# Two counting bursts of 64 rows a tile instead of four of 32, in a recommender kernel

## What was changed

A tile's 128 rows are counted in two bursts of 64 rows (six steps each) instead of four of 32 (three steps each), at high parts 15 and 31; tile 0 keeps four bursts of 32 and tile 1 has 64, 32 and 32. The counts have four banks instead of three; to make room, the last 113 classes of the second layer go to the unused half of an `acc` bank, so that the output addition is two instructions and the first layer of tile t+2 also waits for tile t's output. From tile 2 on the one-hot rows are made in two blocks of 64. The ids of tile 1 are loaded on ScalarE's queue, and GpSimd no longer waits for `lows_first` before it cuts them. The fillers before tile 0's last burst are 5 instead of 8. In the last tiles the transpose comes after 20 high parts instead of 26.

```diff
-COUNT_SLOTS = 3
-STEPS = [(burst + lo, burst + hi) for burst in range(0, TILE, 32) for lo, hi in ((0, 11), (11, 22), (22, 32))]
+COUNT_SLOTS = 4
+SHORT_STEPS, LONG_STEPS = [0, 11, 22, 32], [0, 11, 22, 33, 44, 54, 64]
...
+EARLY_BURSTS = [burst_from(row, SHORT_STEPS) for row in range(0, TILE, 32)]
+SECOND_BURSTS = [burst_from(0, LONG_STEPS), burst_from(64, SHORT_STEPS), burst_from(96, SHORT_STEPS)]
+BURSTS = [burst_from(row, LONG_STEPS) for row in (0, 64)]
-BLOCKS = [(0, 64), (64, 96), (96, 128)]
+SECOND_BLOCKS = [(0, 64), (64, 96), (96, 128)]
+BLOCKS = [(0, 64), (64, 128)]
-HI_BEFORE = [19, 26, 30, 34]
+HI_BEFORE = [15, 31]
-KEEP_WARM = 8
+KEEP_WARM = [8, 8, 5]
...
-        fin = ctx.enter_context(nc.psum_tensor("fin", [P, 2 * BANK], f32))
+        fin = ctx.enter_context(nc.psum_tensor("fin", [P, BANK], f32))
+        def products_psum(t, part):
+            lo, hi = BANKS_OF_CLASSES[part]
+            return fin[:, lo:hi] if part == 0 else acc[:, t % 2 * BANK + D:t % 2 * BANK + D + hi - lo]
...
-        pieces = [(0, 2 * TILE), (2 * TILE, BATCH)]
+        pieces = [(0, TILE), (2 * TILE, BATCH)]
...
-            pool.wait_ge(lows_first, 1)
...
-                nc.vector.tensor_tensor(y[:, t % 2, :], fin[:, 0:CLASSES], b2_s[:, :], ALU.add)\
-                    .then_inc(y_ready, 1)
+                for part, (lo, hi) in enumerate(BANKS_OF_CLASSES):
+                    last = nc.vector.tensor_tensor(y[:, t % 2, lo:hi], products_psum(t, part), b2_s[:, lo:hi], ALU.add)
+                last.then_inc(y_ready, 1)
...
-            act.wait_ge(ids_landed[0], 16)
+            nc.scalar.dma_start(ids_i[:, rows_of(1)], ids[:, rows_of(1)]).then_inc(ids_of_tile_1_landed, 16)
+            act.wait_ge(ids_of_tile_1_landed, 16)
...
-                    if burst == 1 and t + 3 < TILES:
+                    if burst == 0 and t + 3 < TILES:
                         widen_tile(t + 3)
...
-                    if t * COUNT_STEPS + step >= COUNT_SLOTS:
-                        pe.wait_ge(bits_ready, t * COUNT_STEPS + step - COUNT_SLOTS + 1)
+                    step = steps_until(t, lo) - 1
+                    if step >= COUNT_SLOTS:
+                        pe.wait_ge(bits_ready, step - COUNT_SLOTS + 1)
...
                     if t >= 2:
                         pe.wait_ge(h_ready, t - 1)
+                        pe.wait_ge(y_ready, t - 1)
...
             count(1, 0)
             first_tile(9)
+            first_tile(5)
             count(1, 1)
-            first_tile(5)
-            count(1, 2)
             first_tile(6)
             first_tile(7)
-            count(1, 3)
+            count(1, 2)
...
-            first_layer(t + 1, 0, HI_BEFORE[1])
+            first_layer(t + 1, 0, HI // 2)
             transpose_h(t)
-            first_layer(t + 1, HI_BEFORE[1], HI)
+            first_layer(t + 1, HI // 2, HI)
```

More of the change, by code:

```diff
@@ L18, with burst_from @@
 LAST_PIECES = ((CUT, CLASSES), (0, CUT // 2), (CUT // 2, CUT))
-COUNT_SLOTS = 3
-STEPS = [(burst + lo, burst + hi) for burst in range(0, TILE, 32) for lo, hi in ((0, 11), (11, 22), (22, 32))]
-COUNT_STEPS = len(STEPS)
-BURSTS = COUNT_STEPS // COUNT_SLOTS
+COUNT_SLOTS = 4
+SHORT_STEPS, LONG_STEPS = [0, 11, 22, 32], [0, 11, 22, 33, 44, 54, 64]
+def burst_from(row, ends):
+    return [(row + lo, row + hi) for lo, hi in zip(ends, ends[1:])]
+EARLY_BURSTS = [burst_from(row, SHORT_STEPS) for row in range(0, TILE, 32)]
+SECOND_BURSTS = [burst_from(0, LONG_STEPS), burst_from(64, SHORT_STEPS), burst_from(96, SHORT_STEPS)]
+BURSTS = [burst_from(row, LONG_STEPS) for row in (0, 64)]
 FIRST_BLOCKS = [(0, 32), (32, 64), (64, 96), (96, 118), (118, 128)]
-BLOCKS = [(0, 64), (64, 96), (96, 128)]
+SECOND_BLOCKS = [(0, 64), (64, 96), (96, 128)]
+BLOCKS = [(0, 64), (64, 128)]
 CHUNKS = 10
@@ L36, with bursts_of, steps_of, steps_until @@
 LEFT_TILES = range(1, TILES - 1)
-HI_BEFORE = [19, 26, 30, 34]
+HI_BEFORE = [15, 31]
 WARM_UP = 14
-KEEP_WARM = 8
-assert len(HI_BEFORE) == BURSTS and TILES % 2 == 0
+KEEP_WARM = [8, 8, 5]
+assert len(HI_BEFORE) == len(BURSTS) and TILES % 2 == 0
 assert LEFT == 8 and CHUNK_HI * CHUNKS == HI and 11 * HI <= BANK
 def blocks_of(t):
-    return FIRST_BLOCKS if t == 0 else BLOCKS
+    return (FIRST_BLOCKS, SECOND_BLOCKS)[t] if t < 2 else BLOCKS
+def bursts_of(t):
+    return (EARLY_BURSTS, SECOND_BURSTS)[t] if t < 2 else BURSTS
+def steps_of(t):
+    return [step for burst in bursts_of(t) for step in burst]
+def steps_until(t, row=TILE - 1):
+    earlier = sum(len(steps_of(u)) for u in range(t))
+    return earlier + 1 + [lo <= row < hi for lo, hi in steps_of(t)].index(True)
 def blocks_until(t, row):
@@ L110, in recommender @@
         ids_landed = [sem(f"ids_landed{n}") for n in range(2)]
+        ids_of_tile_1_landed = sem("ids_of_tile_1_landed")
         small_landed = sem("small_landed")
@@ L173, in turn_left_bits @@
             def turn_left_bits(t):
-                sp.wait_ge(bits_ready, (t + 1) * COUNT_STEPS)
+                sp.wait_ge(bits_ready, steps_until(t))
                 sp.dma_start(left_dram[:, :], bits[0:LEFT, t % 2, HI - 1, :].bitcast(f32)).then_inc(left_stored, 16)
@@ L282, in one_hot @@
                         dve.wait_ge(digits_ready, t)
-                    dve.wait_ge(counted, (t - 1) * COUNT_STEPS + hi // 32 * COUNT_SLOTS)
+                    dve.wait_ge(counted, steps_until(t - 1, hi - 1))
                 rows = slice(t * TILE + lo, t * TILE + hi)
@@ L341, in _ @@
                     one_hot(t + 2, 1)
-                    one_hot(t + 2, 2)
                     finish(t)
@@ L369, in split_high, with to_bits @@
                     .then_inc(w_high_ready, 1)
[L371 to L374, removed]
+            def to_bits(t, lo, hi):
+                act.wait_ge(counted, steps_until(t, lo))
+                if lo == 0 and t >= 2:
                     act.wait_ge(acc_ready, t - 1)
@@ L379, in to_bits @@
                     bits[:, t % 2, :, lo:hi],
-                    counts[:, step % COUNT_SLOTS, 0:(hi - lo) * HI].rearrange("p (b k) -> p k b", k=HI),
+                    counts[:, (steps_until(t, lo) - 1) % COUNT_SLOTS, 0:(hi - lo) * HI].rearrange("p (b k) -> p k b", k=HI),
                     ACT.Sign).then_inc(bits_ready, 1)
@@ L399, in burst_to_bits @@
             def burst_to_bits(t, burst):
-                for step in range(burst * COUNT_SLOTS, (burst + 1) * COUNT_SLOTS):
-                    to_bits(t, step)
+                for lo, hi in bursts_of(t)[burst]:
+                    to_bits(t, lo, hi)
             def load_left(n):
@@ L429, in _ @@
             widen_tile(2)
+            load_left(6)
             burst_to_bits(1, 2)
-            load_left(6)
-            burst_to_bits(1, 3)
             act.wait_ge(small_landed, 3 * 16)
@@ L435, in _ @@
                 take_high(t)
-                for burst in range(BURSTS):
+                for burst in range(len(BURSTS)):
                     if t + 2 < TILES:
@@ L450, in count @@
                 made = 0
-                for step in range(burst * COUNT_SLOTS, (burst + 1) * COUNT_SLOTS):
-                    if blocks_until(t, STEPS[step][1] - 1) > made:
-                        made = blocks_until(t, STEPS[step][1] - 1)
+                for lo, hi in bursts_of(t)[burst]:
+                    if blocks_until(t, hi - 1) > made:
+                        made = blocks_until(t, hi - 1)
                         pe.wait_ge(hot_ready, made)
-                    if t * COUNT_STEPS + step >= COUNT_SLOTS:
-                        pe.wait_ge(bits_ready, t * COUNT_STEPS + step - COUNT_SLOTS + 1)
-                    lo, hi = STEPS[step]
+                    step = steps_until(t, lo) - 1
+                    if step >= COUNT_SLOTS:
+                        pe.wait_ge(bits_ready, step - COUNT_SLOTS + 1)
                     for r in range(lo, hi):
@@ L470, in first_layer @@
                 if lo == 0:
-                    pe.wait_ge(bits_ready, (t + 1) * COUNT_STEPS)
+                    pe.wait_ge(bits_ready, steps_until(t))
                     if t >= 2:
                         pe.wait_ge(h_ready, t - 1)
+                        pe.wait_ge(y_ready, t - 1)
                 end = HI - 1 if t in LEFT_TILES else HI
@@ L509, in products @@
                 lo, hi = BANKS_OF_CLASSES[part]
-                return nc.tensor.matmul(fin[:, lo:hi], hT[:, t % 2, c, :], w2_s[:, c, lo:hi],
+                return nc.tensor.matmul(products_psum(t, part), hT[:, t % 2, c, :], w2_s[:, c, lo:hi],
                                         start=(c == 0), stop=(c == D_HALVES - 1))
@@ L528, in _ @@
             keep_warm(WARM_UP)
-            for burst in range(BURSTS):
+            for burst in range(len(EARLY_BURSTS)):
                 count(0, burst)
-                if burst < BURSTS - 1:
-                    keep_warm(KEEP_WARM)
-            pe.wait_ge(bits_ready, COUNT_STEPS)
+                if burst < len(EARLY_BURSTS) - 1:
+                    keep_warm(KEEP_WARM[burst])
+            pe.wait_ge(bits_ready, steps_until(0))
```

## The computation

```
B, M, N, D, C = 1024, 100, 5000, 256, 625
bipr = zeros((B, N + 1)).at[arange(B)[:, None], x].set(1.0)[:, :-1]   # multi-hot of the 100 ids of a row
h = bipr @ W1.T + b1          # 1024 x 5000 by 5000 x 256
y = h @ W2.T + b2             # 1024 x 256 by 256 x 625
```

## The kernel as it stood

| | before |
|---|---|
| time, median of 3 (us) | 140.08 (139.87 to 140.44) |
| profiled execution: its time / its span (us) | 140.0 / 138.2 |
| granted TensorE clock, mean | 0.997 |
| busy TensorE / VectorE / ScalarE / GpSimd (us) | 132.4 / 110.0 / 66.9 / 80.0 |
| share of TensorE in the chain that ended last | 95% |
| Sign eviction of counts (L378): mean of one (ns) x count | 546 x 96 |
| one-hot of 64 rows (L289): low digits / high digits (us) | 4.42 / 1.48 |
| TensorE idle before first layer (L478), counting (L460) (us) | 0.0 / 0.0 |

### Profiler output for the unedited kernel

The page is one execution under the profiler, slowest core; times in us unless marked ns, Lnnn a source line. Parts: engine busy times, 40 slices in busy tenths (PEclk is TensorE's granted clock), DMA queues, the critical chain, the costliest instruction groups (busy, mean ns, idle before and its releaser), DMA issues.

```text
span 138.2 us, 3479 instructions
## 1 busy us (share of the span) xinstructions
PE 132.4 (96%) x1502; PEld 107.4 (78%) x1502; DVE 110.0 (80%) x100; ACT 66.9 (48%) x147; POOL 80.0 (58%) x53
## 2 busy tenths in 40 slices
PE   5999889999999999999999999999999999999990
PEld 5999878887867886878868886788687777888770
DVE  2999999999997999699988999699969994010032
ACT  4499698962419514770548151842386054811110
POOL 2699969995049979804991299324980499020000
PEclk9999999999999999999999999999999999999998
DMA  3999994344612010101002100201020100100004
GB/s 85 358 321 299 350 365 145 81 83 82 66 1 97 1 1 5 75 26 1 0 0 97 2 0 5 93 6 1 0 93 6 4 0 31 67 0 5 0 13 172
DMA packets 14811, 10.49 MB, mean 76 GB/s; under 512 B 6996, under 2 KB 13544, under 8 KB 14796
## 3 DMA queue, kind: packets, MB, share of 16 engines
q1 hardware_dynamic: 13564, 9.09, 22.5%
q10 hardware_dynamic: 1232, 1.18, 5.0%
HBM read 7.69 MB, written 2.58 MB: 74 GB/s over the span
## 4 chain that ended last, share of the span: by engine, by line
PE 95%; ACT 1%; DVE 1%; POOL 1%; issue 0%; POOLq 0%
PE acc L478 47%; PE counts L460 19%; PE fin L510 11%; PE fin L466 9%; PE acc L494 6%; PE acc L505 1%; PE acc L489 1%; PE counts L515 1%; ACT bits L378 1%; DVE y L349 1%; POOL ident L203 0%; POOL digit L199 0%; POOL ident L201 0%; POOLq L203 0%; POOLq L199 0%
## 5 line engine op out<-in xcount | busy, mean ns | idle before, releaser
L289 DVE TENSOR_TENSOR hot<-lows,digit_bank 100x4096 bf16<-100x4096 bf16 (+3 forms) x26 | 72.1, 2772 | 5.4 <-ACT highs L355 5.3
L478 PE MATMUL acc<-w_parts,bits 128*128 128x512 f32 x274 | 69.1, 399 | 0.0
L378 ACT ACTIVATE bits<-counts 128x440 fp32r<-128x440 f32 (+1 forms) x96 | 44.7, 546 | 49.6 <-PE counts L460 49.6
L478 PEld LDWEIGHTS acc<-w_parts,bits 128*128 128x128 f32 x274 | 49.1, 188 | 9.7 <-issue 0.2
L460 PEld LDWEIGHTS counts<-hot 100*128 100x128 bf16 x1024 | 29.0, 96 | 5.8 <-issue 5.6
L460 PE MATMUL counts<-hot 100*128 100x40 bf16 x1024 | 31.3, 180 | 0.0
L238 POOL TENSOR_TENSOR left_terms<-w_left,left_bits 128x2048 f32<-128x2048 f32 x6 | 21.6, 3604 | 16.2 <-DMA left_bits<-left_dram 16.2
L245 POOL TENSOR_TENSOR left_terms<-left_terms 128x1024 f32<-128x1024 f32 (+2 forms) x18 | 26.3, 1459 | 1.4
L289 DVE TENSOR_TENSOR hot<-highs,digit_bank 100x1280 bf16<-100x1280 bf16 (+3 forms) x26 | 25.1, 965 | 0.0
L210 POOL TENSOR_TENSOR w_parts<-w_place,w_parts 128x1024 fp32r<-128x1024 f32 x10 | 23.5, 2382 | 1.3 <-ACT w_parts L368 1.3
L510 PE MATMUL fin<-w_s,hT 128*128 128x512 f32 (+1 forms) x56 | 16.4, 432 | 0.0
(11 more groups left out here) (36 smaller groups left out, 34.8 us busy)
## 6 DMA issues: line engine op xcount, KB each, us to landing
w_place<-w SPq DMA_DIRECT2D x10, 512.0 KB, 9.7
out<-y SPq DMA_DIRECT2D x7, 312.5 KB, 2.6
w_left<-w ACTq DMA_DIRECT2D x4, 256.0 KB, 8.6
w_s<-w SPq DMA_DIRECT2D x1, 625.0 KB, 7.7
b_s<-b SPq DMA_DIRECT2D x1, 312.5 KB, 7.6
ids_i<-ids SPq DMA_DIRECT2D x1, 300.0 KB
out<-y ACTq DMA_DIRECT2D x1, 128.0 KB, 2.1
out<-y SPq DMA_DIRECT2D x1, 128.0 KB, 2.2
```

The source lines that it names most:

```text
L289: last = nc.vector.tensor_tensor(hot[:, lo:hi, at:at + width].rearrange("m b (v w) -> m b v w", w=2), digits[:, rows, :].unsqueeze(2).broa ...
L378: nc.scalar.activation(bits[:, t % 2, :, lo:hi], counts[:, step % COUNT_SLOTS, 0:(hi - lo) * HI].rearrange("p (b k) -> p k b", k=HI), ACT. ...
L478: last = nc.tensor.matmul(acc[:, half * BANK:(half + 1) * BANK], bits[:, half, k, :], w_parts[:, k].rearrange("p x d -> p (x d)"), start=( ...
```

## Timing with the edit

The edit hardly moved the run time (+0.40%).

| | before | after |
|---|---|---|
| time, median of 14 runs (us) | 140.22 (139.87 to 140.44) | 140.72 (140.40 to 141.16) |
| ratio, 95% interval | | 1.0040 (1.0031 to 1.0050) |
| profiled execution: time / span (us) | 140.0 / 138.2 | 140.65 / 138.9 |
| granted TensorE clock, mean | 0.997 | 1.000 |
| one steady tile, from the chain (us) | 86.50 - 71.62 = 14.88 | 72.92 - 57.90 = 15.02 |

The changed kernel is slower by 0.4%: 0.43 to 0.70 us by the interval. It gains 0.61 us up to tile 1's first layer and loses it, and more, in the tiles behind it. Lines of the chain, before the change (L478, L349) and after (L508, L378): the start of tile 1's first layer, and the chain's last piece.

A forecast was written before the change was run, and what follows sets the result against it. TensorE's own instruction sequence was taken to bound the kernel. Groups -1.1, bank stall +1.4 and start -0.5 gave about -0.2 us, some lost again on VectorE: no change, 140.0 us, range 138.6 to 141.3.

The forecast's parts named there:

- 0.10 to 0.13 us, over twelve bursts about 1.4 us: TensorE's wait at a burst's sixth step for the second count bank; 0.10 to 0.13 us each, about 1.4 us added.
- Two groups fewer give about 1.1 us: Fewer switches between counting and first layer: a short group costs about 0.09 us more; about 1.1 us saved over six tiles.
- The first layer starts about 0.5 us earlier: At the start, three fillers less let tile 0's last burst begin earlier; about 0.5 us saved.
- VectorE was forecast to get tight: A 64-row one-hot block starts only after the output addition, leaving an estimated 0.2 us on VectorE.
- The slower rival: Both late steps stall and hot blocks miss their turn: 0.25 us a burst, 3.0 us, near 141.4; slower had chance 0.27.
- some of it back: Part of the summed gain of about 0.2 us is lost in VectorE's tight places, leaving no change.

## Afterwards

### Why the prediction was wrong

The prediction said no change, 140.0 us, with 138.6 to 141.3; measured was 140.72 against 140.22, slower by 0.4%. The time lies in the range and every mechanism in the sum was there, but one term was too small and the sum came out on the wrong side.

The main cause of the slower time: a burst of 64 rows has six steps and four count banks, so TensorE's sixth step waits until ScalarE has emptied the second bank. The burst takes 1.80 us where an unbroken one takes 1.62 to 1.64. That is 0.16 to 0.18 us in each of 13 bursts, about 2.2 us. With the first two steps cut smaller (8 and 9 rows instead of 11 and 11), which empties the second bank before TensorE comes to it, and all else kept, the kernel took 138.15 us on a chip where the kernel before took 139.69: 1.1% less than that, and 2.1 us less than the changed kernel would take there by its ratio (140.25). With them cut larger (12 and 12 rows) it took 141.64 us there, 1.4 us more.

- The step that failed is the size of that stall, "0.10 to 0.13 us, over twelve bursts about 1.4 us". The prediction had TensorE reach the sixth step after 54 rows, 1.38 us into the burst, and the traces agree: 54 rows take 1.37 to 1.38 us. It had the bank free too early: at 1.48 to 1.51 us, by the mean eviction and its spacing, where TensorE resumed at 1.55 in the trace. The second eviction of the burst ended 1.49 to 1.53 us after the burst's start, not 1.43 to 1.46. A small error in a late event is a large share of a wait that is the difference of two close times. There were also thirteen such bursts: tile 1's first one was left out.
- "Two groups fewer give about 1.1 us", the saving by fewer changes between counting and first layer: right. The first layer's parts fell from 9.18 to 9.00 us a tile, over six tiles 1.1.
- "The first layer starts about 0.5 us earlier", by three fillers less before tile 0's last burst: right, 0.6 in the traces. With the start's changes alone put into the kernel before, it took 0.49 us less; with eight fillers put back into the changed kernel, it took 0.57 us more, so this gain hangs on the three fillers.
- VectorE was forecast to get tight, since a block of 64 one-hot rows starts only after the output addition. That cost little: 0.20 us, once, in tile 2's first burst. In the steady tiles the blocks were in time, even at the 14.70 us a tile that the kernel with the small first steps took.
- The slower rival, that the fifth and the sixth step both stall and the one-hot rows miss their turn in every burst (141.4 us), did not come about: the chain breaks each burst only after 54 rows, where the sixth step begins, and the one-hot rows were late once.
- The sum by the traces: -1.1 for the groups, -0.6 for the start, +2.2 for the bank wait, +0.2 for tile 2: +0.7 us, against 0.43 to 0.70 measured. The chain itself ends 0.47 us later (136.05 instead of 135.58): the sum leaves out that tile 0's first layer, between tile 1's bursts, gained about 0.2 us too. The prediction had -0.2 and "some of it back".

The trace of the kernel before already held the late time of the second bank. In its burst whose weight loads begin at 65.78 the second eviction ended by 67.28, 1.50 us after them (ScalarE's evictions, windows of 0.02 us):

```profile
67.26:67.28 0.02, 0.02 (x2) 1.00 0.00 0
67.28:67.30 0.02, 0.02 (x1) 1.00 0.00 0
```

With the 0.05 us until TensorE resumes that makes 1.55, and a stall of 0.17 us in place of 0.10 to 0.13.

A fifth count bank was not tried. The counts (4), the digits (1), the two halves of `acc` (2) and `fin` (1) take eight banks now. The Trainium skill, "PSUM — Partial Sum Buffer", section "Specifications (TRN2)", gives eight banks in a partition. By that a fifth would have to be taken from one of these; no run here tried a ninth.

### What to carry to other kernels

When a burst has more steps than buffers, set the time at which its first reused buffer is free against the time at which the producer comes back to it; smaller first steps start the consumer earlier, and here one line of step sizes was worth 2.1 us. When both times lie within some tenths of a microsecond, do not add up the time of the release from means: read from the trace when that very eviction (here the second of a burst) ended, and multiply only then. Fewer changes between two kinds of matmul do pay, here 0.09 us for each group saved, but only as long as the longer group does not outrun its consumer.

### What the runs showed of the hardware

- A wait inside a stream of short matmuls hides in PE's busy time: the chain gave it 0.00 to 0.01 us of issue and PE read 0.10 of 0.10 us busy, while no weight load was at work for 0.10 us, no new one began for 0.20, and the burst was 0.17 us longer.
- An eviction's length hung on its place in the burst as well as on its columns. With first steps of 12 and 12 rows the first two evictions, of 480 columns, took 568 ns on average and those of 400 took 533; with first steps of 8 and 9 rows the first one, of 320 columns, took 437 and those of 480 further on took 631.
- With first steps of 12 and 12 rows four executions lay 1.2 us apart (141.04 to 142.23), while with 8 and 9 four lay within 0.2 us; all eight had the granted clock at 1.000. The cause stays open.
